# The expert's bias copied into PSUM from step 18 on, with a new order of the head and the end

## The edit

From step 18 on (BY_COPY) SyncE loads the row of the step's expert from a new input, broadcast to 128 partitions, into one of four buffers (BIASES); ScalarE copies it into the up bank, and the up products accumulate on it, with no bias product ahead. TensorE reads the number of a step's expert one step earlier. The buffers lie where one of the read-back tiles was, so all three early ranks are now read into the space of the first five experts. In the head, keys and queries, the moments, the step table, the load of ScalarE's silu table and the loads of tiles and experts change places; at the end, six of the adds of rank 0 come behind the loop in place of being spread over its last three steps, the weights by expert are copied in two halves, each behind its own wait, and 2 fill products stand in place of 10.

```diff
 ABOVE = 2 * TT * TOPK * P
-EARLY_RANKS, COUNTED, FILL = TOPK - 1, 22, 10
+EARLY_RANKS, COUNTED, FILL = TOPK - 1, 22, 2
 WARM = 17
...
 BT = 2 * INTER + D
+BY_COPY, BIASES = 18, 4
 COUNT, BEFORE, ONES = TAB + BT, TAB + BT + P, TAB + BT + P + P // 2
...
-def build(nc, xr, ctx_t, const_a, const_b, wpack, w13_in, w2_in, out, rows, results):
+def build(nc, xr, ctx_t, const_a, const_b, wpack, w13_in, w2_in, bias_in, out, rows, results):
     with ExitStack() as ctx:
...
         e_raw = spare[:, 3 * T + SC * PACK:].rearrange("p (s n) -> p s n", s=WRING)
-        picked = [spare[:, 3 * T + SC * PACK:3 * T + SC * PACK + TT * D]]
-        done_experts = split[:, 0:EARLY_RANKS].rearrange("p e a n -> p (e a n)").bitcast(F32)
-        picked += [done_experts[:, n * TT * D:(n + 1) * TT * D] for n in range(EARLY_RANKS - 1)]
+        bias = spare[:, 3 * T + SC * PACK:3 * T + SC * PACK + BIASES * 2 * INTER].rearrange("p (n i) -> p n i", n=BIASES)
+        done_experts = split[:, 0:5].rearrange("p e a n -> p (e a n)").bitcast(F32)
+        picked = [done_experts[:, n * TT * D:(n + 1) * TT * D] for n in range(EARLY_RANKS)]
         picked = [a.rearrange("p (t d) -> p t d", t=TT) for a in picked] + [picked_last]
...
             sem("h1_done"), sem("h3_done"), sem("silu_ready"), sem("h_ready"), sem("down_done"), sem("base_ready"))
+        bias_here = [sem(f"bias_here{n}") for n in range(BIASES)]
+        t_bias = sem("t_bias")
         fetched = [sem(f"fetched{n}") for n in range(RING)]
...
+                home = sp.value_load(plan[0:1, 1, j:j + 1], min_val=0, max_val=BRING - 1)
                 if j < BLOCKS:
                     sp.wait_ge(gathered[j % GATHERS], 16 * (j // GATHERS + 1))
-                home = sp.value_load(plan[0:1, 1, j:j + 1], min_val=0, max_val=BRING - 1)
                 at_least(sp, t_xt, j - RING + 1)
                 sp.dma_start(xg[:, slot, :], blocks[:, bass.ds(home, 1), :].rearrange("p a d -> p (a d)")).then_inc(fetched[slot], 16)
+
+            def load_bias(j):
+
+                e = sp.value_load(plan[0:1, 0, j:j + 1], min_val=0, max_val=E - 1)
+                if j == BY_COPY:
+                    sp.wait_ge(t_w_lo, E)
+                at_least(sp, t_bias, j - BY_COPY - BIASES + 1)
+                sp.dma_start(bias[:, j % BIASES, :], bias_in[bass.ds(e, 1), :].broadcast_to((P, 2 * INTER))
+                             ).then_inc(bias_here[j % BIASES], 16)
...
                 load_tile(n, n)
+                if n < WRING:
+                    load_expert(n + WRING - 1)
             def tile(j, slot, par):
-                if j + WRING < E:
-                    load_expert(j + WRING)
+                if j + WRING + 2 < E:
+                    load_expert(j + WRING + 2)
                 if j + RING < TILES:
                     load_tile(j + RING, slot)
+                if BY_COPY <= j + RING < TILES:
+                    load_bias(j + RING)
...
             sp.wait_ge(t_w_lo, E)
-            sp.wait_ge(t_up, (TT + 1) * EARLY_RANKS)
+            sp.wait_ge(t_up, (TT + 1) * 3)
             sp.wait_ge(due_ready, 1)
...
             for r in range(EARLY_RANKS):
+                if r == 2:
+                    sp.wait_ge(t_up, (TT + 1) * 5)
                 for n in range(RING):
...
             copy_goal()
+            act.activation(primer[:], minus_half[:], ACT.Silu)
...
                     act.activation(diag[:, t, :], cb[:, IDENT:IDENT + P], ACT.Copy, scale=weight[:, t, 2:3]).then_inc(diag_ready, 1)
+
+            def preset(j, par):
+                act.wait_ge(bias_here[j % BIASES], 16 * ((j - BY_COPY) // BIASES + 1))
+                act.wait_ge(t_h, j - 1)
+                act.copy(bank[:, UP + par, 0:2 * INTER], bias[:, j % BIASES, :]).then_inc(t_bias, 1)
...
                     high_weights(j + 3)
+                if BY_COPY <= j + 2 < TILES:
+                    preset(j + 2, par)
                 copy_h(j, par)
...
             each_tile(tile)
-            act.wait_ge(dense_done, 1)
             for n in range(2):
+                act.wait_ge(dense_done, n + 1)
                 act.copy(dense_t[:, n * HALF:(n + 1) * HALF], bank[0:E, n, :]).then_inc(dense_copied, 1)
...
             def tile(j, slot, par):
+                if j + 2 < BY_COPY:
+                    set_spread(j + 2, (slot + 2) % RING)
                 if j + 2 < TILES:
-                    set_spread(j + 2, (slot + 2) % RING)
                     low_x(j + 2, par)
...
                     copy_result(j - 1, (slot - 1) % RING, 1 - par)
-                if j >= TILES - 3:
-                    add_rank(0, range(TT)[3 * (j - TILES + 3):3 * (j - TILES + 4)])
+                if j == TILES - 1:
+                    add_rank(0, range(2))
...
             first_moments(1)
-            first_moments(2)
             row_max(0)
             first_norm(0)
+            first_moments(2)
             dve.wait_ge(warmed, 1)
...
             steps()
+            steps_of()
             fetch_table()
-            steps_of()
             owners()
...
+            add_rank(0, range(2, TT))
             add_rank(1, range(TT))
...
                 pe.wait_ge(values_spread, 1)
+                pe.wait_ge(goal_turn, 1)
                 pe.matmul(bank[:, CNT, 0:5 * JW], sums[0:JW, 1, :], spread_v[:].rearrange("p v j -> p (v j)"), start=True,
...
             def up_tile(j, slot, par):
-                pe.wait_ge(spread_set, j + 1)
-                at_least(pe, t_h, j - 1)
                 dst = bank[:, UP + par, 0:2 * INTER]
-                pe.matmul(dst, spread[:, slot, :], btab[:, :], start=True, stop=False)
-                e = owner[j] = expert(j)
+                if j < BY_COPY:
+                    pe.wait_ge(spread_set, j + 1)
+                    at_least(pe, t_h, j - 1)
+                    pe.matmul(dst, spread[:, slot, :], btab[:, :], start=True, stop=False)
+                else:
+                    pe.wait_ge(t_bias, j - BY_COPY + 1)
+                e = owner[j]
                 pe.wait_ge(t_x_lo, j + 1)
...
                         ins = pe.matmul(dst, a[:, par, half, :], split[:, bass.ds(e, 1), w, cols].rearrange("p a n -> p (a n)"),
-                                        start=False, stop=half == KD - 1 and n == 2)
+                                        start=False, stop=half == KD - 1 and n == 2, skip_group_check=j >= BY_COPY)
                 ins.then_inc(t_up, 1)
...
                     up_tile(j + 1, (slot + 1) % RING, 1 - par)
+                if j + 2 < TILES:
+                    owner[j + 2] = expert(j + 2)
                 turn_h(j, par)
...
             queries(0)
+            keys(1)
             energies(0)
+            energies(1)
             queries(1)
-            energies(1)
-            keys(1)
             pe.wait_ge(cb_in, 16)
...
             pe.wait_ge(spread_set, 1)
+            for j in range(2):
+                owner[j] = expert(j)
             turn_x(0, 0, 0)
...
                 ins = pe.transpose(bank[0:E, t // 4, t % 4 * P:(t % 4 + 1) * P], lg_exp[:, t, :], ident)
-            ins.then_inc(dense_done, 1)
+                if t % 4 == 3:
+                    ins.then_inc(dense_done, 1)
             pe.wait_ge(t_result, TILES)
...
         "const_a": const_a, "const_b": const_b, "wpack": wpack, "w13_in": w13, "w2_in": w2,
+        "bias_in": np.concatenate([g["b1"], g["b3"]], 1),
     }
```

## The program it belongs to

```python
# B, L, D = 4, 256, 256; context (4, 256, 128); INTER = 176; everything float32
x = x + attn(_layernorm(x), ctx)        # softmax(q k^T) applied to the normed rows
n = _layernorm(x).reshape(1024, 256)
scores = softmax(n @ gate_w.T)
_, indices = lax.top_k(scores, 4)       # weights = scores at indices
for e in range(16):
    h = silu(n @ w1[e].T + b1[e]) * (n @ w3[e].T + b3[e])
    y += gw[e][:, None] * (h @ w2[e].T + b2[e])
z = silu(n @ sw1.T + sb1) * (n @ sw3.T + sb3) @ sw2.T + sb2
return x + (y + z)
```

## The kernel as it stood

| | before |
|---|---|
| median of three runs | 210.1 us (209.12 to 210.62) |
| the profiled execution's own time | 206.64 us |
| its span in the trace | 204.4 us |
| TensorE busy | 190.3 us, 93% |
| VectorE busy | 142.8 us, 70% |
| ScalarE busy | 84.6 us, 41% |
| GpSimd busy | 91.5 us, 45% |
| HBM traffic | 142 GB/s over the span |

### Profiler output for the unedited kernel

One profiled execution on the slowest core, in us unless ns is written; L12 is line 12 of the kernel. 1 busy time (PEld: TensorE's weight loads), 2 busy tenths in 40 slices (PEclk: granted clock), 3 DMA queues, 4 the chain that ended last, 5 costly groups with the idle time before them and its releaser, 6 DMA issues.

```text
span 204.4 us, 4225 instructions
## 1 busy us (share of the span) xinstructions
PE 190.3 (93%) x1077; PEld 162.0 (79%) x1077; DVE 142.8 (70%) x442; ACT 84.6 (41%) x224; POOL 91.5 (45%) x103
## 2 busy tenths in 40 slices
PE   7889999999968989999999999999999999978990
PEld 5458777788946879999999999989999999956670
DVE  0699999989686598888865765785555555559165
ACT  2275665514005366666633344334334433345000
POOL 0243234000057757777667777773333344426000
PEclk9999999999999999999999999999999999999579
DMA  6990124667314899999523343443332222298264
GB/s 206 369 358 2 55 89 135 141 141 146 71 42 140 249 322 299 288 273 292 208 84 124 127 152 128 133 142 122 109 105 100 80 77 73 69 377 248 82 200 162
DMA packets 21448, 33.32 MB, mean 163 GB/s; under 512 B 3280, under 2 KB 16472, under 8 KB 21339
## 3 DMA queue, kind: packets, MB, share of 16 engines
q1 hardware_dynamic: 17347, 23.73, 37.8%
q0 software_dynamic: 3792, 8.40, 12.9%
q10 hardware_dynamic: 288, 0.93, 1.4%
HBM read 20.72 MB, written 8.26 MB: 142 GB/s over the span
## 4 chain that ended last, share of the span: by engine, by line
PE 71%; DVE 10%; DMA 8%; SPq 4%; issue 4%; ACT 1%; POOL 1%; DVEq 0%; POOLq 0%
PE bank L1189 19%; PE bank L1210 17%; PE bank L1064 7%; PE bank L1174 4%; PE bank L1199 4%; PE bank L1088 3%; PE bank L1181 3%; DMA blocks<-xr 3%; DMA spare<-results 3%; SPq L320 3%; PE bank L1309 2%; PE bank L1137 2%; PE bank L1053 2%; DVE stats L579 2%; PE bank L1028 2%
## 5 line engine op out<-in xcount | busy, mean ns | idle before, releaser
L389 POOL DMA_INDIRECT results<-spare,goal_i x47 | 48.3, 1028 | 40.2 <-DVE spare L845 34.4
L1210 PE MATMUL bank<-arena,spare 88*128 x188 | 48.3, 380 | 0.0
L382 POOL DMA_INDIRECT blocks<-rows,fetch_i x32 | 32.4, 1011 | 33.1 <-DVE fetch_i L766 23.6
L1189 PE MATMUL bank<-split,xg_hi 128*128 x188 | 45.5, 324 | 1.4 <-issue 0.7
L1189 PEld LDWEIGHTS bank<-split,xg_hi 128*128 128x128 f32 x188 | 32.8, 188 | 2.1 <-issue 2.1
L1210 PEld LDWEIGHTS bank<-arena,spare 88*128 88x128 f32 x188 | 31.9, 189 | 2.7
L533 ACT ACTIVATE spare<-bank 128x176 f32<-128x176 f32 x47 | 14.9, 317 | 37.3 <-PE bank L1189 36.6
L1189 PE MATMUL bank<-split,xg_lo 128*128 x94 | 30.3, 322 | 0.0
L836 DVE TENSOR_TENSOR spare<-bank,spare 128x176 f32<-128x176 f32 x47 | 16.0, 341 | 20.4 <-ACT spare L533 19.6
L528 ACT CAST xg_hi<-bank 128x256 fp32r<-128x256 f32 x47 | 17.5, 373 | 27.5 <-PE bank L1174 26.9
L845 DVE COPY spare<-bank 128x256 f32<-128x256 f32 x47 | 19.8, 422 | 10.4 <-PE bank L1210 10.3
(11 more groups left out here) (172 smaller groups left out, 263.6 us busy)
## 6 DMA issues: line engine op xcount, KB each, us to landing
xg<-blocks SPq DMA_DIRECT2D x46, 128.0 KB
spare<-w_in SPq DMA_DIRECT2D x16, 352.0 KB, 4.8
arena<-w_in SPq DMA_DIRECT2D x1, 2816.0 KB
split<-results SPq DMA_DIRECT2D x2, 1024.0 KB, 7.1
spare<-wpack SPq DMA_DIRECT2D x3, 385.0 KB, 7.6
blocks<-xr SPq DMA_DIRECT2D x4, 256.0 KB, 6.5
rows<-blocks SPq DMA_DIRECT2D x4, 256.0 KB, 2.3
spare<-results SPq DMA_DIRECT2D x1, 1024.0 KB, 5.9
```

Source lines behind the costliest of these rows:

```text
L382: pool.indirect_dma_start(out=blocks[:, t % BRING, :], out_offset=None, in_=rows[:, :], in_offset=bass.IndirectOffsetOnAxis(ap=fetch_i[:, ...
L389: pool.indirect_dma_start(out=results[:, :], out_offset=bass.IndirectOffsetOnAxis(ap=goal_i[:, j:j + 1], axis=0), in_=result[:, slot, :], ...
L1189: ins = pe.matmul(dst, a[:, par, half, :], split[:, bass.ds(e, 1), w, cols].rearrange("p a n -> p (a n)"), start=False, stop=half == KD - ...
L1210: ins = pe.matmul(dst, e_ht[:, par, half, :], w2[:, bass.ds(e, 1), half, :].rearrange("p a n -> p (a n)"), start=half == 0, stop=half == 1)
```

## A guess before measuring

TensorE was taken to set the pace from tile 3 on. Gains of 4.6 (bias products), 1.4 (adds), 1.0 (fills) and 0.5 us (head) sum to 7.5 us, from 210.1 to 202.6 us, range 199.6 to 206.5.

## Timing with the edit

The kernel now needs 3.4% more time.

The changed kernel took 213.69 us (median of 5 runs, 211.98 to 217.65) against 209.12 us for the kernel before (5 runs, 207.24 to 210.62): ratio 1.0336, 95% interval 1.026 to 1.0413, slower. The ratios in this document leave out disturbed executions, so they differ from those of the medians, which here give 1.022.

What follows compares the result with a forecast made beforehand.

Steps and rivals of the forecast that it cites:

- 29 bias products of 0.16 us return 4.6 us: Steps from 18 on: dropping the bias product, one pass over 352 columns on TensorE, saves 4.6 us, all on the path.
- ScalarE has room for a copy of about 0.4 us: Late loop: ScalarE, busy about 0.94 us a step, fits one more 128x352 copy of about 0.4 us in 2.26 us.
- Row loads are covered, since DMA is 0.30 busy and there are four buffers: Late loop: row loads add 0.18 MB a step, some 80 GB/s to 95; four buffers cover the landing.
- Slower only if row loads queue on the DMA queue and the tile loads land late: Bias steps: 128-packet row loads land late, TensorE waits 0.3 us more a step; 216 us; slower by over 1%: 0.04.
- Earlier expert weights and a register load off the path give 0.5 us at the head: Head: gathers start 0.6 us later, against a register load off the first tile load and earlier weights; about 0.5 us net.
- Moving the adds and dropping eight fills give 2.4 us at the end: End: moving adds out of the loop returns about 1.4 us; two fills for ten up to 1.8, counted as 1.

## Afterwards

### Why the prediction was wrong

The forecast was 202.6 us, faster by 7.5 us; the kernel became 3.4% slower. The main cause is SyncE's serial program. Each bias row needs a register load of 0.62 us and an issue of 0.35 us there, which brings its step to 2.33 us against about 2.28 us for TensorE. It no longer runs ahead, tiles come late, and the read-backs at the end (the loads of the results rank by rank) start at 186.86 us instead of 175.97 us. With the load order of before, the kernel took 1.0145 of the time of the kernel before; with the register load taken out too, all bytes kept, it took 0.9797. That is 7.2 us by the ratios, each of which is uncertain by about one point; the traces of these two kernels differ by 4.1 us, of which 2.7 us lie behind the turn (the transposition) of tile 18. The second cause is the order of SyncE's loads, 4 to 5 us.

Point by point:

- **29 bias products of 0.16 us return 4.6 us.** The mechanism was right, the size a little too large. With the copy kept and no row loaded at all the kernel gained 3.7 us over its twin with the bias product; a step went from 2.43 to 2.30 us, so a product was worth 0.12 us. Nor did each step of the kernel before take 2.42 us: the one behind the turn of tile 4 took 3.5 us and one at 133 us took 3.0 us.
- **ScalarE has room for a copy of about 0.4 us.** Right: it took 0.46 us, and the run without row loads shows no cost of it.
- **Row loads are covered, since DMA is 0.30 busy and there are four buffers.** This is the step that failed. It weighed bytes and buffers, and left out the engine that issues the loads. In the kernel before, SyncE waited 35 us in total for gathers and for TensorE between 66 and 190 us, a slack that hid its 1.1 us a step; the loads put 1.2 us more into each step. Bytes were the lesser part, but not shown to be free: with each row load cut to one partition the kernel was no faster (1.019), though SyncE's step grew to 2.46 us in that run and may hide a gain; loads of fixed rows in full cost 2.1 us over no loads, and there the two intervals overlap. In the traces of two kernels that load full rows, one with the register load and one without, a stall between tiles 24 and 30 cost some 3 us, behind a tile load that landed 5.2 us after its issue.
- **Slower only if row loads queue on the DMA queue and the tile loads land late.** The place was close: tiles did land late, and TensorE waited for them. But the rival named the transfers of the queue, and the larger part was the issuing program, which was full. The Trainium skill, "DMA: Bandwidth & Descriptors", section "Issuing engines are not separate DMA queues", says that starting DMAs from several engines saves only the sequencer's time to start them, "which is usually small relative to the DMA itself". Here a row landed 3.9 us after its issue, and SyncE needed about 1.2 us of each 2.33 us step for it: small beside the DMA, and still the larger cost. Moving the loads to another engine was not tried.
- **Earlier expert weights and a register load off the path give 0.5 us at the head.** The sign failed for the order of the loads. Expert j+5 is loaded ahead of tile j+4, and its load waits until two experts further on are split, so each tile load stands behind that wait. SyncE's waits there were 14.7 us, and 6.7 us with the old order, and TensorE waited for tiles. With this order alone put back, the turn of tile 18 went from 113.47 to 108.76 us and the kernel from a ratio of 1.0336 to 1.0145. The rest of the head does gain: with the old order and the bias product in all steps, tile 18 was turned 0.9 us earlier than in the kernel before. The first gather started 0.3 us later in the changed kernel, where 0.6 us were forecast.
- **Moving the adds and dropping eight fills give 2.4 us at the end.** Right as long as the read-backs start early: with the old order and the bias product in all steps, the stretch from the last tile's turn to the end fell from 27.1 to 24.0 us, 3.1 us. In the changed kernel it was 27.6 us, since the twelve register loads of the read-backs begin only behind the last bias load and the two adds inside the last step hold the last result copy behind a read-back that is 10.9 us later.

From kernel to kernel, in points of the ratio: the rest of head and end -1.3, the copy itself -1.8, issues and traffic of the rows +1.0, their register load +3.5, the order of the loads +1.9. Each kernel differs from the next by one part, so the parts add up to the measured 3.4 by construction, and the sum is no check on them; each is uncertain by a point or more, and taken apart in another order they could come out otherwise.

### What to carry to other kernels

When a change adds loads, add up what the issuing engine executes in a step, register loads included, and compare it with the step and not with the DMA's busy share. An engine that only issues has no busy time on the page, so its slack is read from how long it waits; once that is gone, one late transfer is never made up for, and everything behind it in program order is late, here a read-back far from the loop. A load that is moved ahead in such a program takes its wait along, and the loads behind it inherit it.

### What the runs showed of the hardware

- A register load on SyncE took 0.27 us for the load and 0.15 us for what follows it, 0.62 us with the gaps; twelve in a row took 7.0 us (179.86 to 186.86 us).
- A load to a single partition was cheaper to issue (0.28 against 0.35 us) and still made SyncE slower, because the register load behind it took 0.49 instead of 0.27 us. The Trainium skill, "DMA: Bandwidth & Descriptors", section "Why a DMA increments its semaphore by 16 and not by 1", says that for a DMA that uses fewer than 16 engines the issuing sequencer writes the missing increments itself. The longer step would fit that, if the one-partition load used fewer than 16 engines; no run here shows how many it used, or those writes.
- A load of a bias row at a fixed address took 0.59 us to issue where it did not wait, one at an address from a register 0.35 us; why is not shown.
- The same 16 bias products at the end took 3.69 us at a granted clock of 1.00, 5.84 us at 0.62, and 7.19 us at 0.50. TensorE had waited 0.3 us ahead of the first, 3.6 us ahead of the second and 4.3 us ahead of the third.
